# Perceiver layers on eight cores: the running maximum of later score tiles reads the PSUM bank in place of the copy in SBUF

## The diff under test

The maxima of steps 18 to 25 (tiles 5 to 12 of the second group) in the masked and the layer 2 attention take their input from the score's PSUM bank in place of ScalarE's copy. They still come after that copy. TensorE waits, before it writes a bank again, for the maximum that read it as well as for the copy.

```diff
--- before.py
+++ after.py
@@ -223,6 +223,7 @@
     VALUE = [18, 19, 21, 22, 24, 25, *range(26, 33), *range(33, 46)]
     TURN_AT, SPREAD_AT, KEEP_AT, SUM_AT, INVERT_AT, INVERSE_AT, DIVIDE_AT = (14, 27), (15, 29), (36, 46), (37, 47), (39, 48), (40, 49), (43, 50)
     O_TURN_AT, O_COPY_AT, JOINED, O_CLOSE_AT, LAST_TURN_AT, LAST_STEP = 38, 41, 45, 46, 48, 50
+    MAX_OF_BANK = 18
     BY_DVE = ((), (3, 6, 8, 10, 12))
     DVE_ADD = {35: 3, 38: 6, 40: 8, 42: 10, 44: 12}
     VALUES, SPREAD, TURN, SUM = (3, 4), (5, 7), 6, 6
@@ -272,6 +273,8 @@
             if i < self.NI:
                 if i >= 3:
                     pe.wait_ge(S["kept"] if self.kind != "rms" else S["scaled"], i - 2)
+                    if self.kind != "rms" and i - 3 >= self.MAX_OF_BANK:
+                        pe.wait_ge(S["maxed"], i - 2)
                 score(i).then_inc(S["scored"], 1)
             for j in self.tiles_at(self.VALUE, i):
                 pe.wait_ge(S["exped"], j + 1)
@@ -373,6 +376,8 @@
                 bank, top, kept = self.score_bank(i, m), self.top[0:m, g, :], self.probs[0:m, i, :]
                 if self.kind != "rms":
                     dve.wait_ge(S["kept"], i + 1)
+                    if i >= self.MAX_OF_BANK:
+                        kept = bank
                 else:
                     dve.wait_ge(S["scored"], i + 1)
                     nc.vector.tensor_tensor(kept.rearrange("p (h q) -> p h q", h=HG), bank.rearrange("p (h q) -> p h q", h=HG),
```

## What the kernel has to compute

```python
# layers 1 and 3 (masked)
q = (text_hidden @ Wq).reshape(B, T_text, N_HEADS, HEAD_DIM).transpose(0, 2, 1, 3)
...
scores = jnp.einsum('bhtd,bhsd->bhts', q, k) / scale
mask = vision_mask[:, None, None, :]
scores = jnp.where(mask, scores, -jnp.inf)
attn = jax.nn.softmax(scores, axis=-1)
...
out = jnp.einsum('bhts,bhsd->bhtd', attn, v)
# layer 2
def _attn(q, k, v):
    s = jnp.einsum('bhqd,bhkd->bhqk', q, k) * SCALE
    p = jax.nn.softmax(s, axis=-1)
    return jnp.einsum('bhqk,bhkd->bhqd', p, v)
```

## The kernel as it stood

| what | before |
|---|---|
| time, median of 3 runs | 596.69 us (596.25 to 621.21) |
| the profiled execution: time, span of its slowest core | 595.35 us, 594.0 us |
| spans of the eight cores | 579.0 to 594.0 us |
| mean granted TensorE clock of the cores | 0.869 to 0.894 of full speed |
| busy share of the span: TensorE, VectorE, ScalarE, GpSimd | 80%, 63%, 36%, 22% |
| maximum with mask (L387): 48 instructions | 43.0 us, mean 896 ns, shortest 743 ns, longest 1392 ns |
| maximum without mask (L391): 48 instructions | 37.2 us, mean 774 ns, shortest 676 ns, longest 1433 ns |
| subtraction (L364): 104 instructions | 67.1 us, mean 676 ns |
| GpSimd's additions (L346): 68 + 8 instructions | 97.4 + 10.7 us |

### Its profile

The page is one execution under the profiler, slowest core; times in us unless marked ns, Lnnn a source line. Parts: engine busy times, 40 slices in busy tenths (PEclk is TensorE's granted clock), DMA queues, the critical chain, the costliest instruction groups (busy, mean ns, idle before and its releaser), DMA issues. The chain is left out here.

```text
span 594.0 us, 6118 instructions; the slowest of 8 cores (579.0 to 594.0 us)
## 1 busy us (share of the span) xinstructions
PE 477.6 (80%) x2004; PEld 241.2 (41%) x2004; DVE 372.8 (63%) x683; ACT 214.6 (36%) x373; POOL 128.1 (22%) x107
## 2 busy tenths in 40 slices
PE   3999978798766689989893489683848799897885
PEld 1476323254333344435541344252612344453362
DVE  1635699973236854999687758993523279952413
ACT  1533601360251115675263346660110266721001
POOL 0001002880200000286000010881110005820000
PEclk9999989999968799999996569965555999999869
DMA  8980000000899909100340000001202820007700
GB/s 244 327 271 0 2 1 0 0 1 1 267 325 315 341 18 349 71 0 0 100 193 1 1 0 0 2 1 54 124 1 65 307 94 0 1 2 231 312 0 6
DMA packets 5935, 59.78 MB, mean 101 GB/s; under 512 B 1744, under 2 KB 1936, under 8 KB 2960
## 3 DMA queue, kind: packets, MB, share of 16 engines
q1 hardware_dynamic: 4768, 59.27, 29.0%
q10 hardware_dynamic: 1136, 0.13, 0.1%
HBM read 59.26 MB, written 0.13 MB: 100 GB/s over the span
## 5 line engine op out<-in xcount | busy, mean ns | idle before, releaser
L346 POOL TENSOR_TENSOR sums<-sums,weights 128x512 f32<-128x512 f32 (+2 forms) x68 | 97.4, 1433 | 14.8 <-ACT weights L327 10.8
L364 DVE TENSOR_TENSOR weights<-weights,psum 128x512 f32<-128x512 f32 (+2 forms) x104 | 67.1, 676 | 2.7 <-PE psum L265 2.7
L590 PE MATMUL psum<-weights 128*128 128x512 f32 (+1 forms) x104 | 49.7, 627 | 9.1 <-DMA weights<-w_keys 9.1
L160 POOL TENSOR_TENSOR ln_rstd<-ln_var,power 64x1 f32<-64x1 f32 x12 | 6.5, 539 | 229.9 <-DVE ln_var L189 229.9
L333 ACT COPY weights<-psum 128x512 f32<-128x512 f32 (+2 forms) x78 | 45.2, 579 | 22.1 <-PE psum L514 11.3
L327 ACT ACTIVATE weights<-weights 128x512 f32<-128x512 f32 (+2 forms) x52 | 31.8, 630 | 49.1 <-DVE weights L364 49.0
L518 PE MATMUL psum<-weights 128*128 128x512 f32 (+1 forms) x104 | 48.4, 594 | 0.0
L693 DVE TENSOR_REDUCE key_var<-weights 128x8 f32<-128x1024 f32 (+1 forms) x26 | 31.7, 1218 | 25.2 <-ACT weights L661 25.2
L514 PE MATMUL psum<-QT,weights 128*128 128x512 f32 (+1 forms) x104 | 47.3, 592 | 0.0
L387 DVE SCALAR_TENSOR_TENSOR top<-weights,hidden,top 128x512 f32<-128x512 f32 (+1 forms) x48 | 43.0, 896 | 3.5 <-ACT weights L333 0.7
L327 ACT ACTIVATE weights<-weights,hidden 128x512 f32<-128x512 f32 (+1 forms) x52 | 35.6, 717 | 15.9 <-DVE weights L364 15.5
(11 more groups left out here) (419 smaller groups left out, 741.2 us busy)
## 6 DMA issues: line engine op xcount, KB each, us to landing
weights<-w_L_q SPq DMA_DIRECT2D x2, 2560.0 KB, 14.9
weights<-w_L_o SPq DMA_DIRECT2D x2, 2560.0 KB, 11.1
weights<-w_L0f_down SPq DMA_DIRECT2D x1, 3328.0 KB, 14.4
weights<-w_L0f_gate SPq DMA_DIRECT2D x1, 3264.0 KB, 31.6
weights<-w_L0f_up SPq DMA_DIRECT2D x1, 3264.0 KB, 39.4
weights<-w_L3a_v SPq DMA_DIRECT2D x1, 3200.0 KB, 13.5
weights<-w_L0x_q SPq DMA_DIRECT2D x1, 3072.0 KB, 18.0
weights<-w_L0x_o SPq DMA_DIRECT2D x1, 3072.0 KB, 28.3
```

The lines of the kernel that those rows point to most:

```text
L346: tensor_tensor(total[0:m, :], before, self.probs[0:m, j, :], ALU.add).then_inc(done, 1)
L364: nc.vector.tensor_tensor(x, x, M.bank[self.SPREAD[g]][0:m, :], ALU.subtract).then_inc(S["shifted"], 1)
L590: last = nc.tensor.matmul(M.bank[KEY_BANKS[n % 2] + j][0:hi - lo, :], M.ctxT[:, lo:hi], wk[:, at:at + BANK], start=True, stop=True)
```

## Forecast, written ahead of the run

The prediction took VectorE to set the pace where the change acts, with gains capped by TensorE in the masked stages and GpSimd's sums in layer 2: 1.9 + 1.9 + 3 = 6.8 us, giving 590 us, between 586.5 and 596.

## Measured

Slower: a run takes 1.4% more time than it did.

| comparison, both kernels side by side | changed kernel, median (executions) | kernel before, median (executions) | ratio |
|---|---|---|---|
| the first, which is the result | 602.32 us (5), 598.68 to 604.09 | 596.69 us (5), 593.94 to 621.21 | 1.0142, interval 1.0107 to 1.0177 |

By this comparison the change makes the kernel 1.4% slower. Ratios with an interval leave out the executions in which one die ran slower at a lower clock; where further down none was formed, the medians of all executions are set against each other.

A forecast was written before the change was run, and what follows sets the result against it.

The forecast's parts named there:

- The maximum from the bank takes about 0.75 us, not 1.16 us.: VectorE's running maximum beside GpSimd's additions: about 0.75 us from PSUM, some 0.4 us saved in each of eight steps per stage.
- The masked stages gain the 1.9 us that TensorE waited at the second transposes.: Two masked stages: TensorE's waits of 1.89 and 1.90 us for VectorE cap the gain at 1.9 us each.
- Layer 2 gains about 3 us, ended by GpSimd's sums.: Layer 2 cross attention: GpSimd's sums move up only by their idle time, 0.3 us a tile, about 3 us.
- The three gains add up to the end.: Whole kernel: gains of the three attention stages, 1.9 + 1.9 + 3 = 6.8 us, 1.1%, reach the end.
- The later release of the banks does not stall TensorE.: Banks released one VectorE instruction later: no stall, as three banks stand between a maximum and the next score in its bank.
- The step that failed: From stage gains to kernel time: 6.8 us saved gives 590 us, with no term for a change of TensorE clock.
- a rival, at 602 us: Denser matrix work loses granted clock, or PSUM maxima stay near 1.16 us: about 602 us; no separate chance given.

## Looking back

### Why the prediction was wrong

The main cause of the measured 602.32 us, against 596.69 us, is the granted TensorE clock of the cores that ended last, not the change's own work. In each of the five executions at least one pair of neighbouring cores had a mean clock of 0.859 or less, and the slowest core was one of them; the other cores ended at 585.5 to 588.4 us. In the profiled execution two cores were granted no more than 0.81 of the clock from 153 to 313 us, and one of them needed 80.7 us for layer 1's cross attention, where a core of the same execution at full clock needed 68.0 us. These 12.7 us are more than all that the change saves. The mean span of the eight cores was 582.4 us there, against 586.7 us in the profile before: the average core became faster, the slowest one slower.

The change does not bring this stretch about. It began 99 us before the first changed instruction. In repeats side by side on four chips, the changed kernel took 596.00 against 602.48 us, 597.34 against 600.65, 601.36 against 607.02 and 605.75 against 623.40 us for the kernel before (the last two without an interval). On the last of these chips the long stretches were back, two cores having one already in layer 0, which the change does not touch; and there the kernel before had a lowest core clock of 0.766 to 0.822 in its 11 executions, against 0.795 to 0.841 for the changed one. What stays open is why the kernel before was slowed less in the comparison that gave 1.0142: its times there are 593.94 to 621.21 us, and cores and clocks are known only for its profiled execution, 0.869 to 0.894 with no core at 0.81.

Point by point:

- **The maximum from the bank takes about 0.75 us, not 1.16 us.** Right: 0.751 us in the masked layers, 0.691 us in layer 2 (medians on one core), none longer than 0.753 us on any core, with GpSimd adding beside it.
- **The masked stages gain the 1.9 us that TensorE waited at the second transposes.** Right where the clock is full: layer 1's stage went from 70.1 to 68.0 us on the six cores without the stretch, layer 3's from 69.0 to 66.9 us on the cores that had full clock throughout. At 0.81 there is little to gain: TensorE is then nearly the slower engine, the wait was 0.00 to 0.90 us on sixteen cores that had 0.81 in this stage, and with the change in layer 1 alone the kernel took 602.99 us against 602.48 us.
- **Layer 2 gains about 3 us, ended by GpSimd's sums.** The mechanism was right, the size a little high in this comparison: 73.3 to 71.0 us, a mean of 2.3 us. The 3 us came from the idle time of 0.3 us before each of GpSimd's additions in the masked stage; in layer 2 it was 0.21 us. With the change the additions run back to back at 1.41 us each, and the last join waits 2.63 us for them instead of 1.22 us.
- **The three gains add up to the end.** Only in part, and other parts moved by as much. Layer 2's self attention and feed-forward part, which the sum left out, went from 54.1 to 52.0 us, and it goes with the time at half clock in it, 45.6 us on average before and 38.3 us after. That this is the change's doing is not shown: with unused products in place of the change it took 51.6 us, 37.2 us of them at half clock, and with the change in layer 1 alone 53.6 us, 43.8 us of them. Layer 3's self attention took 44.9 us instead of 43.2 us. Its cores differ by more than that in one execution (40.4 to 45.8 us before), and without any part of the change it took 44.4 us in one profile, so a loss by the change is not shown. TensorE waits there for the value weights, 1.8 us on average before and 3.0 us after; why they come later was not tried.
- **The later release of the banks does not stall TensorE.** Right: on a core at full clock TensorE has no wait from the first changed maximum of layers 1, 2 and 3 to the transposes.
- **The step that failed** is the one from the sum to the time: 596.69 us less 6.8 us gives 590 us only if the slowest core is granted the clock that it had before, and in the profile before every core had 0.869 to 0.894. A change of clock stood at nothing in the sum and in the range of 586.5 to 596 us; a loss of it was named as a rival, at 602 us, outside the range. The slowest cores of the five executions had 0.839 to 0.845. That the 602 us was met is luck, as its reason, denser matrix work, is not what began a stretch 99 us before the work had changed. A trial of that reason by itself, 3.6 to 7.1 us of unused products put ahead of the transposes in the kernel before, did not decide it: the mean clock was 0.875, against 0.868 without, but time at half clock counts in it.

The Trainium skill, "TensorE: Matmul & The Clock Gate", Part 1, tells of a peak-current limiter that takes a whole die to 13/16 of the clock, which is 0.81, once three of its cores run dense matmuls. The level agrees with the records here. The extent does not: in the profiled execution cores 0 and 1 had it from 153 us and cores 2 and 3 of the same die never, and in the profile before no core had it, though all eight ran the same work; so here it goes by pairs, and the measurement decides.

So the sum of the parts, 6.8 us or 1.1%, was close to what the change is worth side by side, 0.7% and 0.9% in the two repeats with an interval, though in part by luck, as layer 1's share was missing there; the forecast of the measured comparison was wrong, because a kernel on eight cores is timed by its slowest core, and that core's clock differed between the executions compared by more than the change.

### What to carry to other kernels

Where VectorE and GpSimd work side by side, an operand read from PSUM instead of a copy in SBUF can spare VectorE the collision (0.75 us against 1.16 us here); the gain ends where the next engine sets the pace, and at a lower granted clock that is sooner. With a time that is the slowest of eight cores, read the clock of every core before a difference of 1% is given to the code, and ask whether a stretch at a low clock begins before the first changed instruction. Differences of this size need both kernels side by side on more than one chip: the kernel before had medians of 596.69, 602.48, 600.65, 607.02 and 623.40 us.

### What the runs showed of the hardware that was not expected

- Beside the two levels of 1.2 and 2.4 GHz there is a granted clock of 0.81 of full speed. It came to pairs of neighbouring cores together (0.2 us apart in the profiled execution, each core counted from its own first instruction). In the profiles of three chips it came to all cores, unbroken for at most 22.4 us. In the first comparison and on the fourth chip it held, unbroken, for 66 to 131 us, on two cores of the one and all eight of the other.
- It fell without a difference in TensorE's work: at 140 to 152 us one core that was then granted 0.81 and one that stayed at full clock had TensorE busy 9.68 and 9.67 us of 12. Their DMA traffic did differ, 62 against 164 GB/s.
- The same work took 56.0 us on a core with 52.2 us at half clock and 51.8 us on a core with 38.2 us, in one execution of the kernel before; such differences from core to core are as large as what the change is worth.
- Reading the bank that ScalarE has just copied, with TensorE writing the next, cost VectorE nothing: 0.751 us from PSUM against 0.752 us from SBUF.
